# Attention on one core: pieces and scores one by one, values and sums side by side, three PSUM banks each, and the causal mask moved from TensorE to GpSimd

## The chip, the cores and the metric

The kernel runs on one NeuronCore of a Trainium2 chip. The metric is the device time of the whole program in microseconds (us), measured over several runs; beside it stands one profiled execution, whose rows are shown below. PE is TensorE (PEld its weight loads), DVE is VectorE, ACT is ScalarE, POOL is GpSimd and SP is SyncE, which here issues most of the DMAs.

## The reference

A Macaron block on `x` of shape (8, 1024, 512) in float32. The change touches the attention in the middle.

```python
x = x + 0.5 * ffn(layernorm(x))          # routed experts, top 2 of 8
x = x + attention(layernorm(x))          # below
x = x + 0.5 * ffn(layernorm(x))

# attention: 16 heads of 32, T = 1024, 8 batches
q, k, v = split_heads(x @ Wq.T), split_heads(x @ Wk.T), split_heads(x @ Wv.T)   # ternary weights
q, k = rope(q), rope(k)
scores = einsum('bhqd,bhkd->bhqk', q, k) * HEAD_DIM ** -0.5
scores = where(k > q, -inf, scores)
y = einsum('bhqk,bhkd->bhqd', softmax(scores), v)
return merge_heads(y) @ Wo.T
```

## The kernel before, in words

The program is feed-forward, attention, feed-forward, one after the other, with barriers between them. Attention works in **units**: one batch and one group of four heads, so 8 x 4 = 32 units in order. Each engine has its own instruction list written out by hand, and semaphores tie the lists together. While unit u is scored, the row maxima of unit u+1 are found and unit u+2 and u+3 are projected and rotated.

What TensorE does in one unit (`body` in the tensor block):

* **The loop** over the 12 steps of `STEPS`. A step t is one block of 512 queries (`qb`) and one tile of 128 keys (`kt`). There are 4 steps for the first query block and 8 for the second. In a diagonal step (`kt * P >= qb * QB`, the last 4 steps of each block) queries before the key tile are cut off, so the steps are 512, 384, 256 and 128 queries wide; the others are 512 wide.
* **scores** (L1627): for each head one matmul of keys by queries, up to 512 columns, into a bank of PSUM. The row maximum of each query is already an extra row of `qs`, so the bank holds score minus maximum. Banks go in two pairs, `s_bank[0]` and `s_bank[1]`, one pair of heads each. In a diagonal step two bf16 matmuls of `ident_b` and `hide_q` (L1624) ahead of each pair write -1e30 into the 128 x 128 block above the diagonal, and the scores are added to that. Scores run one step ahead of their use.
* ScalarE's **exps** (L1366) takes each pair of banks in one instruction into `probs[:, t % 2]`, twice a step.
* **weigh** (L1647), once with the values into `pv_bank` and once with `ones` into `den_bank` (the softmax sums): four heads each 32 columns of the array wide, and each matmul runs as two instructions, so 8 rows for each of the two calls.
* **pieces** (L1591): matmuls of unit u+1's queries by its keys (48 a unit, up to 512 columns), whose only use is the row maximum. They lie between the other work, in the slots that `slot_pieces` gives out in proportion to the width of the step. They alternate between two banks, `w_bank[0]` and `w_bank[1]`; piece c waits until VectorE has read piece c-2. VectorE's `piece_max` masks and takes the maximum of a piece on the diagonal with one custom instruction (L1473) against `hide_k`, and uses a plain reduction (L1476) for the others.

The order in a step is: scores of heads 0, 1 of step t+1; pieces of slot 0; scores of heads 2, 3 of t+1; pieces of slot 1; weigh with values; pieces of slot 2; weigh with ones; pieces of slot 3.

* After the loop: the projection of unit u+3 (`project_qk`, 48 matmuls) with one small transpose (`turn_mrow`) inside; in unit g = 0 of a batch also the transposes of the next batch (`turn`), in g = 3 its value projection (`project_v`).

The other lists, as far as the change touches them:

* VectorE also inverts the sums in four quarters (`invert`, L1492; the first query block's in steps 5 and 6), multiplies by the rotary tables (`rope`), and in units g = 0 does the next batch's moments and normalisation.
* GpSimd does `mix` (adds and subtracts of the rotation, four a unit), `rope_los` (L1309, the low parts, four a unit) and `normalise_y` (L1315, two a unit), each a 128x512 instruction.
* SyncE stores the rotated parts (`store_rope`), and after the loop of unit u stores and places the maxima of u+1 (`place_mrow`) and then places the rotated q and k of unit u+2 (`place`, six DMAs of 512 KB). The first piece of a unit waits for `placed`.
* Before the first unit, 48 pieces of unit 0 run alone between TensorE and VectorE.

Of the kernel before, what the change touches and what calls it, by code (L numbers as in the profile page):

```python
# [1049 lines left out]
STEPS = [(qb, kt) for qb in range(SEQ // QB) for kt in range((qb + 1) * QB // P)]  # L1050
# [4 lines left out]
SLOTS = (0, 1, 4, 8, 12)  # L1055


def first_query(t):

    qb, kt = STEPS[t]  # L1060
    return max(kt * P - qb * QB, 0)

# [24 lines left out]
def attention_phase(nc, psum, nbatch, x_src, wqk_src, wv_src, cos_src, sin_src, y_dst, rope_tmp, mrow_tmp):  # L1087
# [4 lines left out]
    with ExitStack() as ctx:  # L1092
# [7 lines left out]
        ident_b = sb("ident_b", [P, P], BF16)  # L1100
        hide_k = sb("hide_k", [P, QB], BF16)
        hide_q = sb("hide_q", [P, P], BF16)
# [29 lines left out]
        s_bank = [psum[:, 0:2], psum[:, 2:4]]  # L1132
        w_bank = [psum[:, 4], psum[:, 5]]
        pv_bank, den_bank = psum[:, 6], psum[:, 7]

        def t_bank(i):
            return (psum[:, 2], psum[:, 3], psum[:, 0], psum[:, 1])[i % 4]

        def v_bank(i):
            return psum[:, 2 + i % 2]  # L1140

        def qk_bank(f):
            return (psum[:, 2], psum[:, 3]) if f == 0 else (w_bank[0], w_bank[1])
# [34 lines left out]
        pv_done = sem("pv_done")  # L1178
        acc_copied = sem("acc_copied")
# [22 lines left out]
        def _(sp):  # L1202
# [44 lines left out]
            def body(u):  # L1247
                if exists(u.plus(3)):
                    wqk_load(u.plus(3))
                if u.g == 0 and exists(u.plus(NG)):  # L1250
                    load_batch(u.b + 1)
                if exists(u.plus(2)):
                    store_rope(u.plus(2))
                store_y(u, 0)
                if exists(u.plus(1)):
                    place_mrow(u.plus(1))
                if exists(u.plus(2)):
                    place(u.plus(2), u.at(2 * NS, 2 * NS))
                store_y(u, 1)
# [20 lines left out]
        @block.gpsimd  # L1280
        def _(pool):
            nc.gpsimd.memset(ident[:], 0.0).then_inc(zeroed, 1)
            nc.gpsimd.memset(ident_b[:], 0.0).then_inc(zeroed, 1)
            nc.gpsimd.memset(hide_k[:], 0.0).then_inc(zeroed, 1)
            nc.gpsimd.memset(hide_q[:], 0.0).then_inc(zeroed, 1)
# [3 lines left out]
            pool.wait_ge(zeroed, 4)  # L1289
            for tile in (ident, ident_b):  # L1290
                nc.gpsimd.affine_select(out=tile[:], in_=tile[:], compare_op=ALU.not_equal, fill=1.0, base=0,
                                        pattern=[[-1, P]], channel_multiplier=1).then_inc(consts_ready, 1)
            nc.gpsimd.affine_select(out=hide_k[:, QB - P:], in_=hide_k[:, QB - P:], compare_op=ALU.is_ge, fill=-BIG, base=0,
                                    pattern=[[-1, P]], channel_multiplier=1).then_inc(consts_ready, 1)
            nc.gpsimd.affine_select(out=hide_q[:], in_=hide_q[:], compare_op=ALU.is_ge, fill=-BIG, base=0,
                                    pattern=[[1, P]], channel_multiplier=-1).then_inc(consts_ready, 1)

            def mix(u):
                for f in range(2):

                    pool.wait_ge(qk_read, u.at(2, f + 1))
                    nc.gpsimd.tensor_tensor(ra[:, f, 0], ra[:, f, 0], rb[:, f, 0], ALU.subtract).then_inc(rope_ready, 1)
                    nc.gpsimd.tensor_tensor(ra[:, f, 1], ra[:, f, 1], rb[:, f, 1], ALU.add).then_inc(rope_ready, 1)

            def rope_los(u):
                for f in range(2):
                    for r in range(2):
                        pool.wait_ge(rope_hi, u.at(4, 2 * f + r + 1))
                        nc.gpsimd.tensor_tensor(ra[:, f, r].bitcast(F32R), ra[:, f, r], roped_hi[:, r].bitcast(F32),  # L1309
                                                ALU.subtract).then_inc(rope_lo, 1)  # L1310

            def normalise_y(u, j):
                pool.wait_ge(inv_ready, u.at(2, j + 1))
                pool.wait_ge(acc_copied, u.at(2, j + 1))
                nc.gpsimd.tensor_tensor(acc[:, j], acc[:, j], den[:, j], ALU.mult).then_inc(y_ready, 1)  # L1315

            def body(u):
                if exists(u.plus(2)):
                    rope_los(u.plus(2))
                normalise_y(u, 0)  # L1320
                normalise_y(u, 1)
                if exists(u.plus(3)):
                    mix(u.plus(3))

            mix(U0)
            rope_los(U0)
            mix(U0.plus(1))
            rope_los(U0.plus(1))
            mix(U0.plus(2))
            each_unit(body)  # L1330

        @block.scalar
        def _(act):
# [19 lines left out]
            def mrow_copy(u):  # L1353
                act.wait_ge(mrow_turned, u.at(1, 1))

                act.wait_ge(mrow_stored, u.at(16, 0))
                nc.scalar.copy(mrow[:], s_bank[0][0:GH * ST, 0, 0:P]).then_inc(mrow_copied, 1)

            def exps(u, t):
                first = first_query(t)  # L1360
                for hp in range(2):
                    act.wait_ge(s_filled, u.at(2 * NS, 2 * t + hp + 1))
                    if hp == 0 and t >= 2:
# [41 lines left out]
            act.wait_ge(consts_ready, 4)  # L1405
# [13 lines left out]
        def _(dve):  # L1419
# [47 lines left out]
            def piece_max(u, c):  # L1467
                h, (i, k0, k1) = c // len(PIECES), PIECES[c % len(PIECES)]
                dve.wait_ge(mx_filled, u.at(NP, c + 1))
                bank, out = w_bank[c % 2][:, 0:k1 - k0], mxp[:, h, c % len(PIECES):c % len(PIECES) + 1]  # L1470
# [78 lines left out]
        def _(pe):  # L1549
# [34 lines left out]
            def piece(u, c):  # L1584
# [4 lines left out]
                if c >= 2:  # L1589
                    pe.wait_ge(mx_read, u.at(NP, c - 1))  # L1590
                nc.tensor.matmul(w_bank[c % 2][:, 0:k1 - k0], qs[0:3 * HD, u.g % 2, h, i * P:(i + 1) * P],  # L1591
                                 ks[0:3 * HD, u.g % 2, h, k0:k1], start=True, stop=True).then_inc(mx_filled, 1)

            def turn_mrow(u):
                pe.wait_ge(mneg_ready, u.at(1, 1))
                nc.tensor.transpose(s_bank[0][0:GH * ST, 0, 0:P], mneg[:].rearrange("p h i -> p (h i)"),
# [12 lines left out]
            def scores(u, t, hp):  # L1609

                qb, kt = STEPS[t]
                first = first_query(t)
                if t == 0 and hp == 0:
                    pe.wait_ge(mrow_placed, u.at(16, 16))
                if t == 0 and hp == 1 and exists(u.plus(2)):

                    pe.wait_ge(qk_read, u.plus(2).at(2, 1))
                if t > 0:

                    pe.wait_ge(exp_done, u.at(2 * NS, 2 * t + hp - 1))  # L1620
                diag = kt * P >= qb * QB
                if diag:
                    for i in range(2):
                        nc.tensor.matmul(s_bank[hp][:, i, first:first + P], ident_b[:], hide_q[:], start=True, stop=False,  # L1624
                                         skip_group_check=True)
                for h in (2 * hp, 2 * hp + 1):
                    mm = nc.tensor.matmul(s_bank[hp][:, h % 2, first:QB], ks[0:3 * HD + 1, u.g % 2, h, kt * P:(kt + 1) * P],  # L1627
                                          qs[0:3 * HD + 1, u.g % 2, h, qb * QB + first:(qb + 1) * QB],
                                          start=not diag, stop=True, skip_group_check=True)
                mm.then_inc(s_filled, 1)  # L1630

            def weigh(u, t, bank):
# [5 lines left out]
                if bank is pv_bank:  # L1638
                    pe.wait_ge(exp_done, u.at(2 * NS, 2 * t + 2))
# [12 lines left out]
            def body(u):  # L1652
# [5 lines left out]
                scores(u, 0, 0)  # L1658
                scores(u, 0, 1)
# [33 lines left out]
            pe.wait_ge(consts_ready, 4)  # L1693
# [73 lines left out]
```

## Time and profile before

| | |
|---|---|
| time before, median of 3 runs | 3833.35 us (3825.36 to 3836.85) |
| the profiled execution's own time | 3823.32 us |
| its span | 3821.6 us |
| mean granted TensorE clock | 0.896 of 2.4 GHz |
| PE busy / DVE / ACT / POOL | 3274.1 / 2237.2 / 1342.5 / 975.4 us |
| attention, from the first turns to the last loop's end | about 665 to 2979 us of the span |

The span is the time of the profiled execution from its first to its last instruction. Attention is some 60% of it. "Busy" for TensorE includes the time in which an instruction fills and drains the array, so two successive rows can overlap; how long a stretch takes is read from the starts of its rows.

### The profile page before, as it was taken

How to read it: one execution, taken by the hardware profiler on the slowest of the kernel's cores; microseconds unless marked ns; L12 is line 12 of the kernel's file. 1: busy time of each engine (PE TensorE's matmuls, PEld its weight loads, DVE VectorE, ACT ScalarE, POOL GpSimd, SP SyncE). 2: the span in 40 equal slices, each digit the busy share in tenths (PEclk: the TensorE clock that was granted, in tenths of full speed). 3: DMA queues.
4: the chain of work that ended last, by engine and by line, in shares of the span. 5: the costliest groups of instructions: out<-in, count | busy, mean ns of one | idle time of the engine just before them, and what ended most of it. 6: DMA issues, size and time to landing. Idle time of an engine off the chain costs nothing. (4 is left out here: it accounts for less than half of the span.)

```text
span 3821.6 us, 55074 instructions
## 1 busy us (share of the span) xinstructions
PE 3274.1 (86%) x19930; PEld 2164.5 (57%) x19930; DVE 2237.2 (59%) x5503; ACT 1342.5 (35%) x2390; POOL 975.4 (26%) x926
## 2 busy tenths in 40 slices
PE   5639996889999999999999999999998677739998
PEld 3428886544554554554554545545543455628887
DVE  6766665466556556566466466475464344366665
ACT  5503332133243243243243243342333333313333
POOL 4315553221111111111111112111110232214554
PEclk8669998889899898999899999999998878869999
DMA  8723332432432432432432523433321544313331
GB/s 284 239 26 100 108 104 95 132 117 86 108 117 86 112 113 86 135 90 86 135 90 86 142 83 104 124 93 93 103 86 43 187 154 138 110 20 96 105 104 47
DMA packets 195973, 417.33 MB, mean 109 GB/s; under 512 B 39750, under 2 KB 48966, under 8 KB 195680
## 3 DMA queue, kind: packets, MB, share of 16 engines
q1 hardware_dynamic: 166592, 346.36, 30.8%
q0 software_dynamic: 29120, 67.45, 5.6%
q8 instruction: 168, 2.75, 0.3%
q14 instruction: 93, 0.76, 0.1%
HBM read 267.79 MB, written 174.33 MB: 116 GB/s over the span
## 5 line engine op out<-in xcount | busy, mean ns | idle before, releaser
L1366 ACT ACTIVATE att_probs<-banks 128x1024 f32<-128x1024 f32 (+3 forms) x768 | 588.3, 811 | 994.0 <-PE banks L1627 991.8
L1473 DVE CUSTOM_DVE_ANT_0 banks<-banks,att_hide_k 128x128 f32<-128x128 f32 (+3 forms) x1024 | 496.2, 502 | 577.1 <-PE banks L1591 574.6
L1591 PE MATMUL banks<-att_ks,att_qs 96*128 96x512 f32 (+3 forms) x1536 | 575.3, 429 | 113.4 <-DMA att_ks<-rope_tmp 77.8
L1591 PEld LDWEIGHTS banks<-att_ks,att_qs 96*128 96x128 f32 x1536 | 296.2, 204 | 615.6 <-DVE att_mxp L1473 332.0
L1627 PE MATMUL banks<-att_qs,att_ks 97*128 97x512 f32 (+3 forms) x1536 | 450.9, 398 | 0.2 <-ACT att_probs L1366 0.2
L1476 DVE TENSOR_REDUCE att_mxp<-banks 128x1 f32<-128x512 f32 x512 | 352.1, 688 | 112.1 <-PE banks L1591 110.8
L1309 POOL TENSOR_TENSOR att_ra<-att_ra,att_roped_hi 128x512 fp32r<-128x512 f32 x128 | 160.6, 1275 | 959.8 <-ACT att_roped_hi L1351 959.8
L1647 PE MATMUL banks<-att_probs,att_v 128*32 128x512 f32 (+3 forms) x3072 | 360.8, 545 | 0.3 <-ACT att_acc L1374 0.3
L1647 PE MATMUL banks<-att_probs,att_ones 128*32 128x512 f32 (+3 forms) x3072 | 350.4, 531 | 0.0
L1627 PEld LDWEIGHTS banks<-att_qs,att_ks 97*128 97x128 f32 x1536 | 275.6, 209 | 28.5 <-ACT att_probs L1366 11.1
L1315 POOL TENSOR_TENSOR att_acc<-att_acc,att_den 128x512 f32<-128x512 f32 x64 | 82.2, 1284 | 727.3 <-DVE att_den L1492 727.3
L1492 DVE RECIPROCAL att_den<-att_den 128x128 f32<-128x128 f32 x256 | 228.5, 924 | 33.6 <-ACT att_den L1373 33.6
L922 DVE SCALAR_TENSOR_TENSOR ffn_expert_hs<-banks,ffn_expert_xg,ffn_expert_hc 128x128 f32<-128x128 f32 x364 | 111.1, 347 | 231.9 <-ACT ffn_expert_hc L883 231.9
L981 PE MATMUL banks<-ffn_wa,ffn_expert_xh 128*128 x1456 | 220.4, 294 | 1.5 <-ACT ffn_expert_xh L876 1.5
L883 ACT ACTIVATE ffn_expert_hc<-banks,ffn_expert_xg 128x128 f32<-128x128 f32 x364 | 113.8, 363 | 290.6 <-PE banks L988 290.6
L466 PE MATMUL banks<-ffn_route_wo,ffn_route_yh 128*128 128x512 f32 x256 | 117.5, 459 | 107.0 <-POOL ffn_route_yl L265 85.0
L1579 PE MATMUL banks<-att_xh,att_wqk 128*128 128x512 f32 x512 | 205.7, 402 | 2.6 <-DVE att_xl L1451 1.9
L988 PE MATMUL banks<-ffn_wa,ffn_expert_xl 128*128 x1456 | 187.9, 273 | 19.3 <-issue 19.3
L1581 PE MATMUL banks<-att_xh,att_wqk 128*128 128x512 f32 x512 | 202.9, 396 | 0.0
L1580 PE MATMUL banks<-att_xl,att_wqk 128*128 128x512 f32 x512 | 202.9, 396 | 0.0
L843 POOL DMA_INDIRECT ffn_expert_xg<-x_rows,ffn_idx x182 | 186.9, 1027 | 59.3 <-issue 59.3
L988 PEld LDWEIGHTS banks<-ffn_wa,ffn_expert_xl 128*128 128x128 f32 x1456 | 180.6, 194 | 23.2 <-issue 23.2
(224 smaller groups left out, 5649.8 us busy)
## 6 DMA issues: line engine op xcount, KB each, us to landing
att_qs<-rope_tmp SPq DMA_DIRECT2D x96, 512.0 KB, 6.8
att_ks<-rope_tmp SPq DMA_DIRECT2D x96, 512.0 KB, 12.7
ffn_route_x<-x SPq DMA_DIRECT2D x32, 1024.0 KB, 6.7
x_rows<-ffn_route_x SPq DMA_DIRECT2D x32, 1024.0 KB, 6.6
att_wqk<-weight_parts SPq DMA_DIRECT2D x32, 1024.0 KB, 13.5
rope_tmp<-att_roped_hi SPq DMA_DIRECT2D x64, 512.0 KB, 3.0
rope_tmp<-att_ra SPq DMA_DIRECT2D x64, 512.0 KB, 3.0
att_xt<-x SPq DMA_DIRECT2D x16, 1024.0 KB, 16.2
```

What stands on the lines that cost most here:

```text
L981: nc.tensor.matmul(bank[:, 2 * e * RANK:2 * (e + 1) * RANK], xh[:, t % 2, k], wa[:, bass.ds(off[e] + k * 2 * RANK, 2 * RANK)], start=e == ...
L988: mm = nc.tensor.matmul(bank[:, 2 * e * RANK:(2 * e + 1) * RANK], xl[:, t % 2, k], wa[:, bass.ds(off[e] + k * 2 * RANK, RANK)], start=Fals ...
L1366: nc.scalar.activation(probs[:, t % 2, 2 * hp:2 * hp + 2, first:QB], s_bank[hp][:, :, first:QB], ACT.Exp, scale=SCALE).then_inc(exp_done, 1)
L1473: nc.vector.tensor_tensor_reduce(out=bank, in0=bank, in1=hide_k[:, QB - (k1 - k0):], scale=1.0, scalar=-BIG, op0=ALU.add, op1=ALU.max, acc ...
L1476: nc.vector.tensor_reduce(out, bank, AX.X, ALU.max).then_inc(mx_read, 1)
L1492: ins = nc.vector.reciprocal(den[:, j, q], den[:, j, q])
L1579: nc.tensor.matmul(bank, wqk[:, r, 0, k], xh[:, k, t], start=k == 0, stop=False)
L1580: nc.tensor.matmul(bank, wqk[:, r, 0, k], xl[:, k, t], start=False, stop=False)
L1581: mm = nc.tensor.matmul(bank, wqk[:, r, 1, k], xh[:, k, t], start=False, stop=k == KT - 1)
L1591: nc.tensor.matmul(w_bank[c % 2][:, 0:k1 - k0], qs[0:3 * HD, u.g % 2, h, i * P:(i + 1) * P], ks[0:3 * HD, u.g % 2, h, k0:k1], start=True, ...
L1627: mm = nc.tensor.matmul(s_bank[hp][:, h % 2, first:QB], ks[0:3 * HD + 1, u.g % 2, h, kt * P:(kt + 1) * P], qs[0:3 * HD + 1, u.g % 2, h, qb ...
L1647: mm = nc.tensor.matmul(bank[rows, first:QB], w, probs[:, t % 2, h, first:QB], start=opening, stop=kt == (qb + 1) * QB // P - 1, skip_grou ...
```

## The change

* The mask matmuls (L1624) and the tiles `ident_b` and `hide_q` go. Scores in a diagonal step are exponentiated unmasked, and GpSimd's new `hide` then puts zeros above the diagonal, in the 128 x 4 x 128 block of `probs` (one `affine_select` for the four heads, 8 a unit). Before weigh with values of such a step TensorE also waits for `hidden`.
* Scores go head by head, into a ring of three banks (`s_bank`); score n waits for the exponential n-3. ScalarE takes one head in one instruction: 48 a unit in place of 24.
* Pieces go in a ring of three banks too: piece c waits for the reading of c-3.
* The order in a step: four times (pieces of a slot, then the score of one head of step t+1), then weigh with values, then weigh with ones. The slots are equal quarters.
* The steps of the second query block are taken as 0, 4, 1, 5, 2, 6, 3, 7 of its key tiles instead of 0 to 7.
* GpSimd's other work moves to places between the selects: `mix` of the second half and `rope_los` of the first at t = 3, `normalise_y` of the first block at t = 7, `rope_los` of the second half at t = 9.

```diff
-STEPS = [(qb, kt) for qb in range(SEQ // QB) for kt in range((qb + 1) * QB // P)]
+NT = QB // P
+STEPS = [(0, kt) for kt in range(NT)] + [(1, kt) for pair in range(NT) for kt in (pair, NT + pair)]
-SLOTS = (0, 1, 4, 8, 12)
+SLOTS = (0, 1, 2, 3, 4)
+RING = 3
-        s_bank = [psum[:, 0:2], psum[:, 2:4]]
-        w_bank = [psum[:, 4], psum[:, 5]]
+        s_bank = [psum[:, i] for i in range(RING)]
+        w_bank = [psum[:, RING + i] for i in range(RING)]
...
# gpsimd
+            def hide(u, t):
+                first = first_query(t)
+                block = probs[:, t % 2, :, first:first + P]
+                pool.wait_ge(exp_done, u.at(GH * NS, GH * t + GH))
+                nc.gpsimd.affine_select(out=block, in_=block, compare_op=ALU.is_ge, fill=0.0, base=0,
+                                        pattern=[[0, GH], [1, P]], channel_multiplier=-1).then_inc(hidden, 1)
             def body(u):
-                if exists(u.plus(2)):
-                    rope_los(u.plus(2))
-                normalise_y(u, 0)
+                for t in range(NS):
+                    if diagonal(t):
+                        hide(u, t)
+                    if t == NT - 1 and exists(u.plus(2)):
+                        mix(u.plus(2), 1)
+                        rope_los(u.plus(2), 0)
+                    if t == 7:
+                        normalise_y(u, 0)
+                    if t == 9 and exists(u.plus(2)):
+                        rope_los(u.plus(2), 1)
                 normalise_y(u, 1)
                 if exists(u.plus(3)):
-                    mix(u.plus(3))
+                    mix(u.plus(3), 0)
...
# scalar
-                for hp in range(2):
-                    act.wait_ge(s_filled, u.at(2 * NS, 2 * t + hp + 1))
...
-                    nc.scalar.activation(probs[:, t % 2, 2 * hp:2 * hp + 2, first:QB], s_bank[hp][:, :, first:QB],
-                                         ACT.Exp, scale=SCALE).then_inc(exp_done, 1)
+                for h in range(GH):
+                    n = GH * t + h
+                    act.wait_ge(s_filled, u.at(GH * NS, n + 1))
...
+                    nc.scalar.activation(probs[:, t % 2, h, first:QB], s_bank[n % RING][:, first:QB], ACT.Exp,
+                                         scale=SCALE).then_inc(exp_done, 1)
...
# tensor
-                if c >= 2:
-                    pe.wait_ge(mx_read, u.at(NP, c - 1))
+                if c >= RING:
+                    pe.wait_ge(mx_read, u.at(NP, c - RING + 1))
...
+            def score(u, t, h):
...
+                if n >= RING:
+                    pe.wait_ge(exp_done, u.at(GH * NS, n - RING + 1))
+                nc.tensor.matmul(s_bank[n % RING][:, first:QB], ks[0:3 * HD + 1, u.g % 2, h, kt * P:(kt + 1) * P],
+                                 qs[0:3 * HD + 1, u.g % 2, h, qb * QB + first:(qb + 1) * QB],
+                                 start=True, stop=True).then_inc(s_filled, 1)
...
                 for t in range(NS):
-                    if t + 1 < NS:
-                        scores(u, t + 1, 0)
-                    pieces(u, t, 0)
-                    if t + 1 < NS:
-                        scores(u, t + 1, 1)
-                    pieces(u, t, 1)
+                    for h in range(GH):
+                        pieces(u, t, h)
+                        if t + 1 < NS:
+                            score(u, t + 1, h)
                     weigh(u, t, pv_bank)
-                    pieces(u, t, 2)
                     weigh(u, t, den_bank)
-                    pieces(u, t, 3)
```

## Rows read from the trace of the kernel before

**Rows 1.** The page: busy time by engine, and two VectorE groups.

```profile
PE 3274.1 (86%) x19930; PEld 2164.5 (57%) x19930; DVE 2237.2 (59%) x5503; ACT 1342.5 (35%) x2390; POOL 975.4 (26%) x926
...
L1492 DVE RECIPROCAL att_den<-att_den 128x128 f32<-128x128 f32 x256 | 228.5, 924 | 33.6 <-ACT att_den L1373 33.6
```

**Rows 2.** Stretches of loops, g = 0 to 3, then the pieces before unit 0.

```profile
core 0: us, PE busy (x) PEld busy (x) DVE busy (x) ACT busy (x) POOL busy (x), PEclk, DMA share, GB/s
1064.20:1115.40 51.20, 47.99 (x320) 22.11 (x321) 35.68 (x107) 24.39 (x34) 6.31 (x5) 0.93 0.13 47
1134.20:1180.70 46.50, 45.61 (x321) 21.33 (x322) 29.03 (x82) 21.47 (x31) 6.30 (x5) 0.96 0.25 88
1192.00:1246.90 54.90, 49.65 (x322) 23.41 (x322) 31.50 (x86) 21.57 (x31) 8.78 (x7) 0.88 0.35 104
1258.20:1315.50 57.30, 52.17 (x322) 24.57 (x322) 31.51 (x86) 21.69 (x31) 8.77 (x7) 0.82 0.34 100
721.30:756.50 35.20, 25.70 (x48) 13.05 (x48) 26.60 (x82) 1.14 (x2) 7.46 (x6) 0.54 0.64 170
```

**Rows 3.** Who waited for whom in attention: us in total, times, longest.

```profile
PE banks L1591 <- DMA att_ks<-rope_tmp: 77.8, 16, 6.1
```

**Rows 4.** TensorE in order of time, start of a g = 2 loop.

```profile
1192.07 0.70 PE L1627 MATMUL banks<-att_qs,att_ks 97*128 97x512 f32 x2
...
1195.42 1.06 PE L1647 MATMUL banks<-att_probs,att_v 128*32 128x512 f32 x8
1196.31 1.04 PE L1647 MATMUL banks<-att_probs,att_ones 128*32 128x512 f32 x8
1197.28 0.28 PE L1624 MATMUL banks<-att_hide_q,att_ident_b 128*128 128x128 bf16 x2
...
1202.65 0.44 PE L1591 MATMUL banks<-att_ks,att_qs 96*128 96x128 f32 x1 [4.37 <-DMA att_ks<-rope_tmp]
...
1207.33 0.44 PE L1624 MATMUL banks<-att_hide_q,att_ident_b 128*128 128x128 bf16 x2
```

**Rows 5.** TensorE in order of time, full steps and one pair of masks.

```profile
1154.85 0.64 PE L1591 MATMUL banks<-att_ks,att_qs 96*128 96x512 f32 x2
1155.43 1.07 PE L1647 MATMUL banks<-att_probs,att_v 128*32 128x512 f32 x8
...
1158.07 0.73 PE L1591 MATMUL banks<-att_ks,att_qs 96*128 96x256 f32 x2
1158.64 1.09 PE L1627 MATMUL banks<-att_qs,att_ks 97*128 97x512 f32 x4
1159.57 0.57 PE L1591 MATMUL banks<-att_ks,att_qs 96*128 96x384 f32 x2
...
1163.54 0.29 PE L1624 MATMUL banks<-att_hide_q,att_ident_b 128*128 128x128 bf16 x2
...
1164.18 0.29 PE L1624 MATMUL banks<-att_hide_q,att_ident_b 128*128 128x128 bf16 x2
```

**Rows 6.** Stretches: steps 1 to 3, steps 4 to 11, two steps (columns as in rows 2).

```profile
1069.55:1077.74 8.19, 7.99 (x80) 4.44 (x77) 5.63 (x16) 2.95 (x7) 2.16 (x2) 1.00 0.35 130
1149.36:1180.66 31.30, 31.12 (x212) 14.21 (x211) 24.64 (x68) 13.74 (x20) 3.80 (x3) 1.00 0.12 43
1153.52:1163.01 9.49, 9.31 (x56) 4.15 (x53) 8.54 (x23) 4.90 (x6) 1.18 (x1) 1.00 0.01 2
```

**Rows 7.** Exponentials in attention by form: total us, mean ns.

```profile
L1366 ACT ACTIVATE att_probs<-banks 128x1024 f32<-128x1024 f32 x376 | 365.7, 1026 | 471.3 <-PE banks L1627 471.2
L1366 ACT ACTIVATE att_probs<-banks 128x512 f32<-128x512 f32 x126 | 68.4, 595 | 125.2 <-PE banks L1627 125.2
```

**Rows 8.** GpSimd groups by form: total us, mean ns.

```profile
L1309 POOL TENSOR_TENSOR att_ra<-att_ra,att_roped_hi 128x512 fp32r<-128x512 f32 x128 | 160.6, 1275 | 959.8 <-ACT att_roped_hi L1351 959.8
...
L248 POOL TENSOR_SCALAR_AFFINE_SELECT ffn_route_fold<-ffn_route_fold 128x8 f32<-128x8 f32 x8 | 1.5, 191 | 0.9
...
L858 POOL TENSOR_SCALAR_AFFINE_SELECT ffn_expert_ident<-ffn_expert_ident 128x128 f32<-128x128 f32 x2 | 0.6, 292 | 0.3
```

More of the change, by code:

```diff
@@ L1061, in first_query, with diagonal @@
     return max(kt * P - qb * QB, 0)
+def diagonal(t):
+    qb, kt = STEPS[t]
+    return kt * P >= qb * QB
+DIAGONALS = [t for t in range(NS) if diagonal(t)]
 def slot_pieces(t, slot):
@@ L1178, in attention_phase @@
         pv_done = sem("pv_done")
+        hidden = sem("hidden")
         acc_copied = sem("acc_copied")
@@ L1257, in body @@
                 if exists(u.plus(2)):
-                    place(u.plus(2), u.at(2 * NS, 2 * NS))
+                    place(u.plus(2), u.at(GH * NS, GH * NS))
                 store_y(u, 1)
@@ L1298, in mix @@
[L1298 to L1310, printed above, removed]
+            def mix(u, f):
+                pool.wait_ge(qk_read, u.at(2, f + 1))
+                nc.gpsimd.tensor_tensor(ra[:, f, 0], ra[:, f, 0], rb[:, f, 0], ALU.subtract).then_inc(rope_ready, 1)
+                nc.gpsimd.tensor_tensor(ra[:, f, 1], ra[:, f, 1], rb[:, f, 1], ALU.add).then_inc(rope_ready, 1)
@@ new lines, in rope_los @@
+            def rope_los(u, f):
+                for r in range(2):
+                    pool.wait_ge(rope_hi, u.at(4, 2 * f + r + 1))
+                    nc.gpsimd.tensor_tensor(ra[:, f, r].bitcast(F32R), ra[:, f, r], roped_hi[:, r].bitcast(F32),
+                                            ALU.subtract).then_inc(rope_lo, 1)
+            def hide(u, t):
[4 more added lines that the diff above has]
+                                        pattern=[[0, GH], [1, P]], channel_multiplier=-1).then_inc(hidden, 1)
@@ L1403, in body @@
                         v_copy(u.b + 1, i)
[L1405 removed]
+            act.wait_ge(consts_ready, 2)
             roots(0)
@@ L1607, in pieces @@
                     piece(u.plus(1), c)
-            def scores(u, t, hp):
+            def score(u, t, h):
                 qb, kt = STEPS[t]
-                first = first_query(t)
-                if t == 0 and hp == 0:
+                first, n = first_query(t), GH * t + h
+                if n == 0:
                     pe.wait_ge(mrow_placed, u.at(16, 16))
-                if t == 0 and hp == 1 and exists(u.plus(2)):
+                if n == 1 and exists(u.plus(2)):
                     pe.wait_ge(qk_read, u.plus(2).at(2, 1))
[L1618 to L1630, printed above, removed]
+                if n >= RING:
[3 more added lines that the diff above has]
+                                 start=True, stop=True).then_inc(s_filled, 1)
             def weigh(u, t, bank):
@@ L1638, in weigh @@
                 if bank is pv_bank:
-                    pe.wait_ge(exp_done, u.at(2 * NS, 2 * t + 2))
+                    pe.wait_ge(exp_done, u.at(GH * NS, GH * t + GH))
+                    if diagonal(t):
+                        pe.wait_ge(hidden, u.at(len(DIAGONALS), DIAGONALS.index(t) + 1))
                     if opening and qb > 0:
@@ L1657, in body @@
                     pe.wait_ge(xl_ready, u.b * ST + 2 * ST)
-                scores(u, 0, 0)
-                scores(u, 0, 1)
+                for h in range(GH):
+                    score(u, 0, h)
                 for t in range(NS):
-                    if t + 1 < NS:
-                        scores(u, t + 1, 0)
-                    pieces(u, t, 0)
-                    if t + 1 < NS:
-                        scores(u, t + 1, 1)
-                    pieces(u, t, 1)
+                    for h in range(GH):
+                        pieces(u, t, h)
+                        if t + 1 < NS:
+                            score(u, t + 1, h)
                     weigh(u, t, pv_bank)
-                    pieces(u, t, 2)
                     weigh(u, t, den_bank)
-                    pieces(u, t, 3)
                 if exists(u.plus(3)):
```

42 lines of the change are left out of this document (18 added, 24 removed).

## The prediction

> **What bounds the kernel now.** I read the page first. TensorE is busy 86% of the span, VectorE 59%, the others far less [rows 1]. The change touches attention alone, so next come the stretches of one batch's four loops [rows 2]: 51.2, 46.5, 54.9 and 57.3 us for the same 320 or so TensorE instructions, with TensorE busy in 90 to 98% of them. The reader should see two things there. TensorE sets the pace, and the same work takes 8 to 11 us longer in g = 2 and 3, where the granted clock is 0.88 and 0.82 against 0.96. The table of waits says what sets these off: 16 times the first piece waits for the DMA that places its keys, 77.8 us in all, 4.9 us each [rows 3]. In order of time [rows 4]: the first score starts at 1192.07, weigh(0) at 1195.42, and with the scores of step 2 done TensorE stands still for 4.37 us until 1202.65. The placing is issued after the loop before and takes its own time, so nothing in the loop moves that landing. After the stall TensorE runs for a while at the lower of its two levels (1.2 GHz in place of 2.4).
>
> Last I look at where a full step's time goes, 9.49 us for two steps, so 4.75 each [rows 6]. VectorE is busy for 8.54 of it, with twelve pieces and three reciprocals of 0.92 [rows 1]: (8.54 - 2.77) / 12 = 0.48 us a piece, 2.9 us for the six of a full step, and 4.75 in the two steps that also carry two reciprocals. That is close to TensorE's own pace, and it decides this forecast.
>
> **The change part by part**, at 2.4 GHz unless said otherwise.
>
> *Masks.* A pair of scores with its two masks takes 1164.18 - 1163.54 = 0.64 us, four scores without take 1159.57 - 1158.64 = 0.93, 0.47 a pair [rows 5]: 0.17 a pair, 0.35 a step. Narrower steps save less, as their weight loads bind; I put 0.35, 0.28 and 0.16 for 384, 256 and 128 columns. Two query blocks would give 2.3 us a unit. The masks of steps 0 and 1 lie in the start of the loop, where TensorE waits for ScalarE anyhow, so 1.6 us are on the path.
>
> *Side by side.* Weigh directly after weigh costs 1196.31 - 1195.42 = 0.89 us, weigh before full-width work 0.97 [rows 4], and two 512 pieces before a weigh 0.58 against 0.47 [rows 5]. One separate weigh less saves about 0.1 + 0.13 = 0.23. In nine steps of a unit pieces lie between the two calls now: 2.1 us. TensorE: Matmul & The Clock Gate (Part 3, The mechanism) in the Trainium skill says a weight load is pulled ahead of running matmuls only when it uses other row groups; the edges of 0.1 us agree. By it alone the whole saving would come, which is the second case below.
>
> *What takes it back: the burst.* Now the six pieces of a full step all stand before the two weighs, where they lay in three places with a weigh between. Time 0 is the step's first piece. It is filled at 0.45, VectorE reads the first three by 0.45 + 3 x 0.5 = 1.95, and TensorE knows at about 2.1. Piece 6 may not start earlier, three banks notwithstanding. TensorE would reach it at 1.85 (five pieces of 0.2, three scores of 0.23, an edge). Its weight load is then no longer hidden, so piece and last score take 0.6 more, and the weighs 0.89 + 0.97: 4.6 us. Where long pieces come first (steps 4, 6) piece 3 is read 0.3 later: 4.95. Steps 5 and 6 carry the reciprocals: 4.75 and 5.1. Full steps 4, 5, 6, 8, 10 give 4.95, 4.75, 5.1, 4.6, 4.55; steps 7, 9, 11 (four, three and two pieces, weighs of 384, 256, 128) 3.6, 2.6, 1.2. Sum 31.35 against 31.3 now [rows 6]: nothing is left of 3.0 us. Steps 1 to 3, worked alike, give 3.3 + 2.4 + 2.15 = 7.85 against 8.19: 0.35 saved.
>
> *Start of the loop.* Two banks in one instruction take 1.03 us at 1024, a 512 exponential 0.60 by its mean (0.54 start to start in a row of two) [rows 7]. First score filled at 0.4, four exponentials end at 2.6, the select follows. The trace has no select of 128x512. The forms 128x8 and 128x128 take 0.19 and 0.29, so 0.84 ns a column, hence 0.61 for 512; any other GpSimd work of that size takes 1.28 [rows 8]. Lower end 0.3, upper 1.28; I take 0.6, as it is the same operation. weigh(0) starts at 3.4, as now (1195.42 - 1192.07 = 3.35) [rows 4]. With 1.28 it is 4.1, and the 15 ordinary units lose 10 us. Later selects have two weighs and the score burst to hide behind (3 us or more); the moved GpSimd work is 5.1 us between selects that are two steps (9 us) apart, and the second half's low parts are stored some 4 us before the maxima are placed. I cost them at nothing; without that cover each costs its 0.6.
>
> *ScalarE.* 48 exponentials of at most 0.6 are 2.4 us a full step, of 4.6. Nothing, also for the ring of three.
>
> *Units that wait for the DMA.* The landing is fixed, so what is saved in the 5.2 us of work before it (1197.28 - 1192.07) only lengthens the wait. The first piece now stands ahead of the four scores of step 2, which move behind the stall: step 1 after the landing took 1207.33 - 1202.65 = 4.7 us at the lower clock [rows 4] and will take 5.6, 0.9 lost. Then at that clock VectorE is no bound, TensorE is, and the savings count nearly double: 1.0 in step 2, 0.1 in step 3, 0.4 in step 4. Steps 5 to 11 gain 0.3. Net 0.9 us saved, bounds -1 and +3.
>
> *Pieces before unit 0.* 35.2 us, VectorE busy 26.6 [rows 2]: a ring of two leaves it idle. With three it is nearly full: 27, saves 8.
>
> **Sum:** 15 ordinary units x 0.35 + 16 waiting units x 0.9 + 8 = 5 + 14 + 8 = 27 us. The profiled execution (3823.3, span 3821.6) becomes 3796; the median is 1.0026 times as large, so **3806**.
>
> **The rivals.**
>
> *The freed time arrives* (0.20). Masks and edges save 1.6 + 2.1 = 3.7 us in each of 31 units, 115, with the 8 above 123: 3700 x 1.0026 = 3710; half of it gives 3760. For it: VectorE idles a third of the loops or more in g = 1 to 3 [rows 2], and three banks smooth what two don't. Against: piece 6 behind piece 3.
>
> *The burst costs more* (0.16). If each of the five full steps waits 0.2 longer than I wrote, 5 x 0.2 x 31 = 31 us and the gain is gone: 3833, no change. The slow select leads to the same region.
>
> *The clock* (0.22), the other side. Before weigh(0) TensorE stands still part of the time, and now has 0.6 us less to do there; in the 16 waiting units it stands 5.4 (1202.65 - 1197.28) instead of 4.4 us. The g = 1 loop's 0.96 is 46.5 x 0.04 x 2 = 3.7 us at the lower level, and it has no DMA wait [rows 2]. One such stretch more in each unit costs about 1.7 us (half of 3.4), 31 x 1.7 = 53, less the 27: 3823 + 26, times 1.0026, 3859. It decides from 16 units on. For it: g = 2 and 3 show that a stall is followed by 13 and 21 us at 1.2 GHz (54.9 x 0.12 x 2, 57.3 x 0.18 x 2). Against: the weighs get denser, which may shorten these stretches, and g = 0 and 1 show little of it. The same page of the Trainium skill (A second HAM failure mode: psum-queue depth-cycling) says that TensorE, idling briefly between groups as it cycles through banks, can swing between both levels. By that rule the waits for piece 3 alone would lower the clock; the trace doesn't bear it out in steps 4 to 11, whose stretch has clock 1.00 with TensorE waiting for maxima.
>
> **Chances and range.** Small gain 0.42, freed time arrives 0.20, no change 0.16, clock 0.22. Differences under 0.3% (11.5 us) can't be told from no change. Edges of the first case fall below that bound and the burst case may keep a little: faster 0.59, same 0.18, slower 0.23. The small gain alone spans 3780 to 3825; with half of each outer case the range is 3738 to 3855.
>
> **What would show it.** In the profile after: no L1624 rows; two weighs 0.9 apart; full steps of 4.6 to 5.0 with TensorE's piece loads waiting for VectorE's maxima, where I am right, and of 4.2, where the freed time arrives; 5 us waits for the placing, 16 of them; selects of 0.6; the pieces before unit 0 in 27 us; loops of g = 0 and 1 less than 1 us shorter. The forecast is wrong if the mean clock in the loops moves by more than 0.02, if the select takes over 1 us, or if the first-piece wait grows past 6 us.

## The result, and the profile after

The changed kernel takes 3704.6 us in the median of 4 runs (3694.7 to 3712.5) against 3829.4 us of the kernel before beside it (3823.8 to 3836.9): a ratio of 0.967, with a 95% interval of 0.965 to 0.970. It is 125 us faster. The forecast was 3806 with a range down to 3738, so the direction was right, and both the size and the range were wrong. The time lies on the case that I called "the freed time arrives" (3710), but that is luck: the case had the wrong cause, as the experiments show.

The page of the changed kernel first: busy time by engine, the reciprocals, and the new select.

```profile
PE 3144.2 (85%) x18906; PEld 2125.7 (57%) x18906; DVE 2198.8 (59%) x5503; ACT 1429.8 (39%) x3158; POOL 1138.5 (31%) x1178
...
L1319 POOL TENSOR_SCALAR_AFFINE_SELECT att_probs<-att_probs 128x512 f32<-128x512 f32 x256 | 162.4, 635 | 1251.9 <-ACT att_probs L1385 1251.9
...
L1511 DVE RECIPROCAL att_den<-att_den 128x128 f32<-128x128 f32 x256 | 228.8, 925 | 35.3 <-ACT att_den L1392 35.3
```

The 1024 mask matmuls are gone, TensorE is busy for 130 us less (at whichever clock), and a select takes 0.635 us. Next the stretches: the pieces before unit 0 (25.7 us from the first piece's start to the last's end, in a window of 25.9), the four loops of one batch in the order of [rows 2], steps 1 to 3, steps 4 to 11, and steps 5 and 6, as in [rows 6].

```profile
core 0: us, PE busy (x) PEld busy (x) DVE busy (x) ACT busy (x) POOL busy (x), PEclk, DMA share, GB/s
714.00:739.90 25.90, 22.03 (x58) 13.00 (x56) 21.91 (x67) 2.38 (x4) 10.02 (x8) 0.68 0.66 190
1035.30:1082.60 47.30, 44.13 (x288) 21.58 (x288) 36.34 (x109) 26.73 (x57) 14.17 (x15) 0.93 0.14 51
1101.50:1146.50 45.00, 43.83 (x288) 21.07 (x288) 27.47 (x83) 24.06 (x54) 13.81 (x15) 0.92 0.25 90
1157.90:1208.50 50.60, 44.02 (x289) 21.30 (x287) 30.16 (x87) 24.19 (x54) 13.82 (x15) 0.93 0.38 113
1219.90:1270.50 50.60, 43.74 (x290) 21.12 (x288) 30.22 (x87) 24.19 (x54) 13.82 (x15) 0.93 0.38 112
1108.78:1116.11 7.33, 7.33 (x74) 4.55 (x70) 4.69 (x15) 3.87 (x12) 3.38 (x4) 0.97 0.10 36
1116.11:1146.51 30.40, 29.49 (x199) 14.01 (x195) 22.80 (x68) 15.46 (x33) 9.16 (x10) 1.00 0.16 61
1120.94:1130.40 9.46, 9.15 (x57) 4.10 (x53) 8.92 (x24) 5.32 (x10) 0.63 (x1) 1.00 0.06 23
```

Compare the loops: 51.2, 46.5, 54.9, 57.3 us before [rows 2], now 47.3, 45.0, 50.6, 50.6. The two that wait for the placing gain 4.3 and 6.7 us, the ordinary g = 1 gains 1.5. In the same two the clock rose from 0.88 and 0.82 to 0.93; in g = 1 it fell from 0.96 to 0.92, so that its gain is what was left after some 3.4 us more at the lower level. The wait itself did not shrink; the table of waits has 88.5 us where [rows 3] has 77.8:

```profile
PE banks L1610 <- DMA att_ks<-rope_tmp: 88.5, 16, 7.0
```

TensorE in order of time at the start of that g = 2 loop, beside [rows 4]:

```profile
1161.24 1.06 PE L1661 MATMUL banks<-att_probs,att_v 128*32 128x512 f32 x8
1162.09 1.07 PE L1661 MATMUL banks<-att_probs,att_ones 128*32 128x512 f32 x8
1168.52 0.45 PE L1610 MATMUL banks<-att_ks,att_qs 96*128 96x128 f32 x1 [5.35 <-DMA att_ks<-rope_tmp]
...
1173.53 0.74 PE L1610 MATMUL banks<-att_ks,att_qs 96*128 96x512 f32 x1
```

It stands still for 5.35 us, as forecast, then step 1 takes 5.0 us where 5.6 was forecast. What follows the landing is what differs. These are the stretches from the landing to the end of the lower level of the clock, two of the kernel before (g = 2 and g = 3), then one of the changed kernel (g = 2):

```profile
1202.65:1215.50 12.85, 12.85 (x69) 6.21 (x69) 4.35 (x14) 2.70 (x4) 0.00 (x0) 0.50 0.37 145
1268.72:1287.20 18.48, 18.48 (x85) 9.01 (x85) 6.21 (x18) 5.72 (x8) 0.00 (x0) 0.50 0.26 104
```

```profile
1168.52:1174.00 5.48, 5.48 (x25) 2.92 (x26) 2.23 (x8) 1.54 (x4) 0.64 (x1) 0.50 0.59 236
```

From the landing on TensorE was busy without a gap in all three, and the clock came back after 12.9 and 18.5 us before, after 5.5 us now. Over all 16 waits of the kernel before it took from 4.1 to 19.0 us, 13.0 in the mean; in the changed kernel 3.8 to 6.1, 5.3 in the mean. At half the clock TensorE loses about half of such a stretch: 3.7 and 6.5 us less in these two loops, which is most of the 4.3 and 6.7.

Last a full step in the new order (step 5):

```profile
1120.94 0.50 PE L1610 MATMUL banks<-att_ks,att_qs 96*128 96x512 f32 x1
1121.28 0.40 PE L1640 MATMUL banks<-att_qs,att_ks 97*128 97x512 f32 x1
1121.51 0.46 PE L1610 MATMUL banks<-att_ks,att_qs 96*128 96x512 f32 x2
1121.81 0.45 PE L1640 MATMUL banks<-att_qs,att_ks 97*128 97x512 f32 x1
1122.29 0.50 PE L1610 MATMUL banks<-att_ks,att_qs 96*128 96x512 f32 x1
1122.62 0.40 PE L1640 MATMUL banks<-att_qs,att_ks 97*128 97x512 f32 x1
1122.86 0.74 PE L1610 MATMUL banks<-att_ks,att_qs 96*128 96x256 f32 x2
1123.43 0.40 PE L1640 MATMUL banks<-att_qs,att_ks 97*128 97x512 f32 x1
1123.77 1.07 PE L1661 MATMUL banks<-att_probs,att_v 128*32 128x512 f32 x8
1124.65 1.04 PE L1661 MATMUL banks<-att_probs,att_ones 128*32 128x512 f32 x8
1125.62 0.44 PE L1610 MATMUL banks<-att_ks,att_qs 96*128 96x384 f32 x1
```

It takes 4.68 us (1120.94 to 1125.62), the two weighs are 0.88 apart, and the gap of 0.48 between 1121.81 and 1122.29, where 0.23 would do, is most likely a piece that waits for VectorE. The burst is there, and it costs about what I wrote for this step (4.75).

### The profile page after: what moved, and what is told of

The parts are those of the page before. It is cut to its first block and busy times, and to the rows that moved or that the text cites. A ratio compares the mean times of both kernels' runs of the same rounds, so it can differ in the third digit from the quotient of the medians.

```text
span 3708.4 us, 54300 instructions
## 1 busy us (share of the span) xinstructions
PE 3144.2 (85%) x18906; PEld 2125.7 (57%) x18906; DVE 2198.8 (59%) x5503; ACT 1429.8 (39%) x3158; POOL 1138.5 (31%) x1178
## 5 line engine op out<-in xcount | busy, mean ns | idle before, releaser
L1385 ACT ACTIVATE att_probs<-banks 128x512 f32<-128x512 f32 (+3 forms) x1536 | 679.7, 499 | 822.4 <-PE banks L1640 814.2
L1610 PE MATMUL banks<-att_ks,att_qs 96*128 96x512 f32 (+3 forms) x1536 | 587.4, 416 | 139.4 <-DMA att_ks<-rope_tmp 88.5
L1640 PE MATMUL banks<-att_qs,att_ks 97*128 97x512 f32 (+3 forms) x1536 | 545.5, 386 | 36.0 <-DVE att_xl L1470 11.7
L1319 POOL TENSOR_SCALAR_AFFINE_SELECT att_probs<-att_probs 128x512 f32<-128x512 f32 x256 | 162.4, 635 | 1251.9 <-ACT att_probs L1385 1251.9
L1640 PEld LDWEIGHTS banks<-att_qs,att_ks 97*128 97x128 f32 x1536 | 305.4, 204 | 141.0 <-ACT att_probs L1385 76.4
L1661 PE MATMUL banks<-att_probs,att_v 128*32 128x512 f32 (+3 forms) x3072 | 353.0, 533 | 0.0
L1661 PEld LDWEIGHTS banks<-att_probs,att_ones 128*32 128x32 f32 x3072 | 103.9, 116 | 170.2 <-issue 159.2
```

The costliest lines, as they stand in the source:

```text
L1385: nc.scalar.activation(probs[:, t % 2, h, first:QB], s_bank[n % RING][:, first:QB], ACT.Exp, scale=SCALE).then_inc(exp_done, 1)
L1610: nc.tensor.matmul(w_bank[c % RING][:, 0:k1 - k0], qs[0:3 * HD, u.g % 2, h, i * P:(i + 1) * P], ks[0:3 * HD, u.g % 2, h, k0:k1], start=Tru ...
L1640: nc.tensor.matmul(s_bank[n % RING][:, first:QB], ks[0:3 * HD + 1, u.g % 2, h, kt * P:(kt + 1) * P], qs[0:3 * HD + 1, u.g % 2, h, qb * QB ...
L1661: mm = nc.tensor.matmul(bank[rows, first:QB], w, probs[:, t % 2, h, first:QB], start=opening, stop=kt == (qb + 1) * QB // P - 1, skip_grou ...
```

## The experiments

Names: `a_` edits the changed kernel, `b_` the kernel before. All times are medians; the kernel before ran beside each group at 3827 to 3828 us.

**First group: one part undone at a time.** `a_apart` sets the weighs apart again.

```diff
-SLOTS = (0, 1, 2, 3, 4)
+SLOTS = (0, 1, 4, 8, 12)
...
-                    for h in range(GH):
-                        pieces(u, t, h)
-                        if t + 1 < NS:
-                            score(u, t + 1, h)
+                    if t + 1 < NS:
+                        score(u, t + 1, 0)
+                        score(u, t + 1, 1)
+                    pieces(u, t, 0)
+                    if t + 1 < NS:
+                        score(u, t + 1, 2)
+                        score(u, t + 1, 3)
+                    pieces(u, t, 1)
                     weigh(u, t, pv_bank)
+                    pieces(u, t, 2)
                     weigh(u, t, den_bank)
+                    pieces(u, t, 3)
```

> The changed kernel with the two weighs of a step apart again (two scores, pieces, two scores, pieces, weigh with values, pieces, weigh with ones, pieces; slots 1/12, 3/12, 4/12, 4/12); rings of three, select and step order stay. Freed array time: nine edges of 0.23 us come back in each of 31 units, +65 us, about 3770, and the stretches at the lower clock stay 6.8 us long. Clock: the order decides how soon the clock comes back after the wait for the placing; the stretches of g = 2 and 3 grow back to 13 to 20 us, +50 us by themselves, 3755 or more with the mean clock of those loops at 0.88 and 0.82. Burst, as forecast: edges and waits for piece 3 cancel, 3705.

Measured 3864.1 (ratio 1.009, 1.006 to 1.012), +160 over the changed kernel. It is no clean test: two scores directly behind each other in a ring of three wait for ScalarE, 80.7 us in all against 9.2 in the changed kernel. `a_mid` below is cleaner.

`a_order` takes the second block's steps as 0 to 7.

> The changed kernel with the steps of the second query block in their old order 0 to 7. All theories: within 10 us of 3705, since widths, pieces and instructions are the same in number; if the narrow steps between full ones are what lets VectorE catch up, +10 to +30 us, seen as more waiting of the piece loads for VectorE in steps 4 to 7.

Measured 3697.5 (0.967, 0.964 to 0.969): no difference to the changed kernel that these runs can tell. That does not make the two orders equal: by the clock's records in its trace it was at the lower level for 61 us less than the changed kernel (178 against 239 us, counted from the first loop's start to the last loop's end, as below), which is worth some 30.

`a_two` puts the pieces in two of the three banks (`w_bank[c % 2]`, waiting for `c - 1`).

> The changed kernel with pieces in a ring of two banks. Burst, as forecast: piece 6 would wait for the reading of piece 4 and piece 5 for 3, about 0.5 us more in each of five full steps, +75 us, plus 8 us in the pieces before unit 0: near 3790. Freed array time with VectorE well ahead: +8 us and little else, 3715 to 3725.

Measured 3950.6 (1.032, 1.029 to 1.035): +246 us. That is far beyond what I wrote for it; some 73 of it are clock (386 us at the lower level against 239). The order of the change only pays with the third bank.

`a_mask` brings the mask matmuls back and drops the select.

```diff
+                if diagonal(t):
+                    nc.tensor.matmul(s_bank[n % RING][:, first:first + P], ident_b[:], hide_q[:], start=True, stop=False, ...)
```

> The changed kernel with the mask as a bf16 matmul ahead of each score in diagonal steps, and no select on GpSimd. Freed array time: 1.6 us a unit on the path, +50 us, 3755. Burst: masks are hidden where piece 6 waits for VectorE, so half of it, +25 us. Clock: masks add activity for TensorE at the start of the loop, so the clock would fall less, and the loss is under 25 us.

Measured 3782.5 (0.988, 0.986 to 0.991): +78, more than any of the three cases, with hardly more time at the lower clock than in the changed kernel (242 us against 239).

**Second group: the wait for the placing, and one edge.** `b_early` and `a_early` let SyncE place before it handles the maxima, whose two DMAs ScalarE now issues.

```diff
-                if exists(u.plus(1)):
-                    place_mrow(u.plus(1))
                 if exists(u.plus(2)):
+                    sp.wait_ge(rope_stored, u.plus(2).at(64, 64))
                     place(u.plus(2), ...)
...
# scalar, after mrow_copy
+                    place_mrow(u.plus(1))
```

> The kernel before, with one thing changed: SyncE places q and k of unit u+2 before it handles the maxima of u+1 (whose two small DMAs ScalarE issues itself), so the placing starts about 9 us earlier and lands before the first piece. Clock theory: each wait of 4.9 us brings a stretch of 14 to 20 us at the lower clock; both go, the loops of g = 2 and 3 fall from 55.4 and 56.2 to 47 or 48, 8 batches x 16.5 = 130 us, 3700. Rival, the wait costs only itself: 78 us, 3750. Rival, the small DMAs queue behind the large ones: a new wait at the first score, no gain.

> The changed kernel with the same earlier placing. Clock theory: the loops of g = 2 and 3 come down from 51.2 and 50.6 to about 45, the level of g = 1, 8 x 11.5 = 90 us, 3615; and the distance to the kernel before with the same edit is then what the change is worth without its effect on the clock: about 8 us a batch and 9 before unit 0, 70 to 85 us in place of 125. Rival, the change saves its array time in every unit alike (3.7 us): distance 123.

Measured 3746.4 (0.980, 0.976 to 0.983) and 3671.5 (0.960, 0.956 to 0.963). Both are faster, by 82 and 33 us, and the distance between them is 75 us, as written. The times themselves missed 3700 and 3615 by 46 and 56 us, because the third case of the first expectation came true in part: the small DMAs of the maxima land late while the large ones are under way, and the first score waits for them. Here is that wait in `a_early`, then the first of the two small DMAs there and in the changed kernel, with the median time from issue to landing at the end:

```profile
PE banks L1640 <- DMA att_qs<-mrow_tmp: 73.9, 17, 14.0
mrow_tmp<-att_mrow ACTq DMA_DIRECT2D x32, 16.0 KB, 8.0
mrow_tmp<-att_mrow SPq DMA_DIRECT2D x32, 16.0 KB, 1.4
```

`a_mid` moves only the last slot's pieces, to between the two weighs.

```diff
                     for h in range(GH):
-                        pieces(u, t, h)
+                        if h < 3:
+                            pieces(u, t, h)
...
                     weigh(u, t, pv_bank)
+                    pieces(u, t, 3)
                     weigh(u, t, den_bank)
```

> The changed kernel with the pieces of the last slot between the two weighs; nothing else. Freed array time: one edge of 0.23 us comes back in 10 steps of 31 units, +71 us, 3775. Burst: VectorE gets a weigh's time to read before the last piece, so the waits for piece 3 vanish and the edge is paid for: 3705 within 15. Clock: if the lower-clock stretches of g = 2 and 3 grow from 6.8 to 13 us or more, another +50.

Measured 3848.0 (1.006, 1.004 to 1.008): +143, more than both of my terms together, and it is the edges and the clock. After the landing of the placing the clock stayed low for some 20 us in 11 of the 16 units. Its g = 2 loop, to be set beside 50.60 us and 0.93:

```profile
1172.40:1231.30 58.90, 52.60 (x290) 23.17 (x288) 31.18 (x87) 24.08 (x54) 13.78 (x15) 0.83 0.33 97
```

`b_side` sets the weighs of the kernel before side by side, with its two banks.

> The kernel before with the two weighs side by side (pieces of equal quarters around the two pairs of scores, ahead of both weighs); its two banks for pieces, pairs of scores and mask matmuls stay. Freed array time: -2.1 us a unit, 3765. Burst with two banks: the last pieces wait for VectorE, as in the changed kernel with two banks (+246 us), so 3900 to 4000, seen as piece loads waiting for VectorE's maxima.

Measured 3915.2 (1.023, 1.019 to 1.027): +87, at the lower end of what I wrote. The burst with two banks costs more than the edges save.

**Third group: nearly no wait.** The split placing puts q ahead of the maxima and k behind them, all on SyncE. `place` gets an argument that chooses q (0) or k (1); the cut is from `a_split`.

```diff
+                if exists(u.plus(2)):
+                    sp.wait_ge(rope_stored, u.plus(2).at(64, 64))
+                    place(u.plus(2), u.at(GH * NS, GH * NS), (0,))
                 if exists(u.plus(1)):
                     place_mrow(u.plus(1))
                 if exists(u.plus(2)):
-                    place(u.plus(2), u.at(GH * NS, GH * NS))
+                    place(u.plus(2), None, (1,))
```

> The kernel before; SyncE places q of unit u+2 when the last scores are filled, then handles the maxima of u+1, then places k. Neither the first piece nor the first score should wait for a DMA any more. Clock theory: loops of g = 2 and 3 at the level of g = 1, 45 to 46 us, near 3700, below the kernel with the whole placing early (3746, where the first score waits for the maxima).

> The changed kernel with the same split placing. 3600 to 3625: the 3671 of the whole placing early less its 74 us of waits for the maxima, or a good part of them. Distance to the kernel before with the same edit 75 to 90 us if some 40 to 50 of the 125 us came through the wait and the clock after it.

Measured 3659.5 (0.956, 0.954 to 0.958) for the kernel before with it, and **3585.7 (0.937, 0.935 to 0.939)** for the changed kernel with it, the fastest of all, 119 us below the changed kernel. Both came out below what I had written (near 3700, and 3600 to 3625). The waits for the placing shrink to 0.9 us in all and 10.9. The g = 2 and 3 loops of `b_split`, then the same two of `a_split`:

```profile
1169.30:1214.30 45.00, 44.12 (x322) 20.93 (x322) 31.51 (x86) 21.47 (x31) 8.79 (x7) 1.00 0.36 113
1225.50:1270.40 44.90, 44.02 (x321) 20.88 (x321) 31.45 (x86) 21.40 (x31) 8.78 (x7) 1.00 0.37 115
```

```profile
1140.30:1184.20 43.90, 41.59 (x290) 20.21 (x288) 29.94 (x87) 23.94 (x54) 13.83 (x15) 1.00 0.38 119
1195.60:1238.50 42.90, 41.54 (x290) 20.20 (x288) 29.96 (x87) 23.93 (x54) 13.85 (x15) 1.00 0.34 107
```

In the kernel before, a wait of 4.9 us a unit, once gone, gives back 10 and 12 us in the loops that had it, and the clock is at 1.00 in them. With the clock out of the picture the change is worth 1.1 and 2.0 us in these two loops.

Whether the rest of the 125 us is the clock can be counted. These are the attention stretches of the four profiled executions, in the order before, changed, `b_split`, `a_split`:

```profile
757.00:2979.00 2222.00, 2061.20 (x12559) 1135.98 (x12558) 1286.14 (x3300) 805.32 (x1180) 382.51 (x303) 0.93 0.35 100
748.00:2866.00 2118.00, 1934.16 (x11530) 1099.09 (x11531) 1250.15 (x3300) 891.94 (x1947) 546.12 (x559) 0.94 0.37 105
757.00:2815.00 2058.00, 1969.83 (x12560) 1093.96 (x12560) 1286.37 (x3301) 802.92 (x1180) 382.76 (x303) 0.98 0.38 108
748.00:2741.00 1993.00, 1881.90 (x11530) 1073.01 (x11528) 1244.15 (x3300) 886.60 (x1946) 545.97 (x559) 0.98 0.39 111
```

The change shortens attention by 104 us with the wait and by 65 without it, 39 apart. The time at the lower level in these stretches, which are a little longer than from the first loop to the last, is 332, 242, 97 and 87 us. Half of the differences is 45 and 5 us, 40 apart. So, by one execution of each, the part of the gain that goes away with the wait is the clock.

`as_mid` is `a_mid` on top of the split placing, `b_select` the select alone in the kernel before.

> The changed kernel with split placing and the last slot's pieces between the two weighs. If that slot's +143 us (3848 against 3705) was 70 of edges and 70 of longer stretches at the lower clock after the wait, then without the wait it costs 60 to 80 us over the split placing alone, and the mean clock stays. If it was all in the order, +140 again.

Measured 3674.5 (0.960, 0.958 to 0.961): +89 over `a_split`, a little above the 60 to 80 written, against +143 with the wait. So at least 54 of the 143 were clock. The 89 are 2.9 us a unit, and the profiled executions put 12 of them down to the clock as well (111 us at the lower level against 87), which leaves about 2.5 for pieces between the weighs. Its g = 3 loop, 45.7 against 42.9 at the same clock of 1.00:

```profile
1218.20:1263.90 45.70, 44.76 (x290) 19.45 (x288) 30.86 (x87) 23.51 (x54) 13.82 (x15) 1.00 0.34 111
```

> The kernel before with GpSimd's select in place of the mask matmuls and GpSimd's other work moved as in the change; pairs of scores, two banks for pieces, weighs apart, old step order. My price for the masks: 1.6 us a unit, -50 us, 3779. By the changed kernel with masks back in (+78): -78 us, 3750. If less array work lowers the clock more after the wait, or selects come late between narrow steps, no gain.

Measured 3773.8 (0.989, 0.984 to 0.995): -54, near my price for the masks. But that is no measure of the masks: its runs spread from 3755 to 3813, and its profiled execution, the fastest, 68 us below that of the kernel before, was at the lower level of the clock for 242 us from the first loop to the last, against 328 there. That alone is worth 43.

**Fourth group: one part undone, without the wait.**

> The changed kernel with split placing and the steps of the second block in the old order. Under the wait the old order gave 3697.5 against 3704.6 with 61 us less at the lower clock; without the wait the clock is out of it: within 10 us of 3586. If the new order helps VectorE to catch up, +10 to +30.

> The changed kernel with split placing and the mask matmuls back, one ahead of each score of a diagonal step, no select. With the wait they cost 78 us. Array time alone by my forecast: +50 us; by the select put into the kernel before (-54): +50 too. If they are worth more where pieces and scores alternate: 70 to 80, as with the wait.

> The changed kernel with split placing and two banks for pieces. With the wait +246. If the waits for VectorE's readings are the cause, 5 to 7 us a unit, +160 to +220 without the wait as well, and 10 of it before unit 0; if half of it was clock, +120.

Measured 3612.8 (0.945, 0.941 to 0.948), 3648.4 (0.953, 0.951 to 0.954) and 3828.0 (1.000, 0.998 to 1.001): +27, +63 and +242 over `a_split`. The last of these lies beyond what I wrote, the masks between my two cases. The 27 of the old step order don't show a cost of the order itself. Its waits for the placing are back in part, 23.8 us against 10.9, and it was at the lower clock for 120 us against 85, worth 17; the two together are about the whole:

```profile
PE banks L1615 <- DMA att_ks<-rope_tmp: 23.8, 15, 2.4
```

Masks cost 2.0 us a unit, of which 0.5 is clock (116 us at the lower level against 85). Without its third bank the change loses 169 us to `b_split` (3659.5), the old order with the same placing, where with three it gains 74. That loss is partly clock too: 222 us at the lower level against 85 in `a_split`, worth 68 of the 242. TensorE's weight loads for pieces, waiting for VectorE's two kinds of reading, in `as_two`, then in `a_split`:

```profile
PEld banks L1615 <- DVE att_mxp L1497: 230.9, 391, 4.2
...
PEld banks L1615 <- DVE att_mxp L1500: 163.4, 356, 1.1
```

```profile
PEld banks L1615 <- DVE att_mxp L1497: 204.6, 393, 5.0
...
PEld banks L1615 <- DVE att_mxp L1500: 95.7, 263, 0.8
```

## Why the prediction was wrong, point by point

*The 125 us split in two.* Without the wait the change is worth 3659.5 - 3585.7 = 74 us; with it 125. So 51 us came by way of the wait and the clock behind it, where I had allowed for 14 in the waiting units altogether; in the profiled executions this part is 39, and the clock's share of it, as counted above, is all of it. Of the 74, 9.5 are the pieces before unit 0, and the rest is 2.1 us a unit where I had 0.35.

*Units that wait for the DMA: the step that failed.* "Net 0.9 us saved" was 4.3 and 6.7 in the batch shown. I had the wait right (5.4 written, 5.35 seen) and the loss in step 1 roughly. I took for granted that the clock would stay low as long as before. It came back after 5.5 us instead of 12.9 and 18.5. My clock rival had the mechanism and its price, and only one direction: I let stretches grow and never let them shrink, though I had written down that denser weighs may shorten them. Its own direction came true in g = 1, where the clock fell from 0.96 to 0.92. The sign I had named for being wrong, a clock in the loops that moves by more than 0.02, showed in three of the four loops. No case let the clock rise, and so the range stopped at 3738. Besides, half of the freed time is 3823 - 61 = 3762, times 1.0026 3772, and not the 3760 that I wrote. A change to an order around a stall moves the clock both ways, as `a_mid` shows with the other sign.

*The burst: mis-sized.* I let it take back all of 3.0 us in steps 4 to 11, 31.35 against 31.3. They took 30.40 at clock 1.00, so it took back about 2.1. Steps 5 and 6 were 9.46 where I had 9.85, and steps 1 to 3 7.33 where I had 7.85. An ordinary g = 1 loop gained 1.5 and not 0.35. (Step 0, from 6.9 to 7.3 us with more of it at the lower clock, takes 0.4 back.) The hand schedule let every piece cost VectorE 0.5 us and never let the ring catch up. Which of these errors weighs most is not shown.

*Edges.* 2.1 us a unit was written for nine of them, 0.23 each, though the rows used for it give 0.08 + 0.11 = 0.19 [rows 4, 5]. `as_mid`, with ten edges, costs some 2.5 us a unit at the same clock, 0.25 each. Right in kind and size. The sentence on weight loads that I cited for it from the Trainium skill (TensorE: Matmul & The Clock Gate, Part 3, The mechanism) does not fit this trace as it stands: four scores, each with a weight load of 0.19 us (median, L1627) into the same 97 rows, take 0.93 us together [rows 5], so these loads lie behind running matmuls too. What makes an edge is open.

*Masks.* 1.6 us a unit written. With the clock's part taken off, `as_mask` gives 1.5, `b_select` 0.8 and `a_mask`, where the wait stands, 2.5. My price lies among them; the runs don't pin it down.

*Pieces before unit 0.* 27 written, 25.7 seen, of 35.2: right.

*Start of the loop, select, ScalarE, GpSimd.* The select takes 0.635 (0.6 written), the first weigh starts 3.35 us into the loop (1161.24 - 1157.89) as before, and no wait for the select shows among TensorE's larger ones. Right.

*g = 0.* These loops gained 3.9 in the batch shown, where I gave them 0.35. Without the wait they also gain most, 49.6 to 45.2 with a clock of 0.97 and 1.00. VectorE is busiest there. That the third bank helps VectorE over the moments and the normalisation is a guess; no run separates it.

*The rivals.* The freed time (3.7 us a unit in every unit) is refuted as a cause, though its 3710 fits: without the wait 64 us are left for 31 units, 2.1 each. That is nearer to its half than to my 0.35. The burst as a cancelling of everything is refuted for three banks and true for two (`b_side`, `as_two`).

*What stays open.* Why the clock came back sooner. A piece between the weighs (`a_mid`) lengthens the time at the lower clock, while TensorE is busy throughout by the trace. The select alone, in the old order (`b_select`), brings it down from 328 to 242 us, and so does the new order with its masks kept (`a_mask`, 242), but both together get no further (239). I have no rule for it that the runs bear out.

## What to carry to other kernels

Where a profile shows a stall of some us and a low clock behind it, price the stall with its shadow: here 4.9 us of wait carried about 6 more with it, and any edit near it moves that shadow in either direction. Remove the stall first (here a few lines that issue half of the placing earlier, worth 168 us in the kernel before, more than the whole change); then the rest can be measured, and the spread of the runs falls too (16 us over 7 runs of the kernel before, 5 over 4 with the split placing). Even then, set the time at the lower clock beside every difference: of the 27 us of `as_order` it held 17. When work is gathered into bursts to save switches, the depth of the ring decides: with the wait gone, the same order gains 74 us over the old one with three banks for the pieces and loses 169 with two.

## What the runs showed of the hardware that was not expected

* TensorE busy without a gap at the lower clock for 18.5 us before it rose, in the kernel before, and 5.5 us in the changed one. TensorE: Matmul & The Clock Gate in the Trainium skill (A second HAM failure mode: psum-queue depth-cycling) says that brief idling between groups can swing the clock. `as_two`, which waits for banks most and for no placing, has a clock of 0.93 in a g = 1 loop where `a_split` has 0.96, so the trace agrees in direction. The busy stretches of the first sentence are another case, with no idling in them.
* A DMA of 16 KB issued while 3 MB are under way takes 8.0 us to land (`a_early`, median), against 1.4 with none of them ahead (the changed kernel) and 3.9 with half of them (`a_split`). In `a_early` it does so although ScalarE issues it and the profile puts it on a queue of its own (q10, the large ones on q1).
* GpSimd's select: 0.19, 0.29 and 0.635 us for 8, 128 and 512 columns, so a straight line through two short forms in [rows 8] gave the long one within 4%.
